# Last feed-forward stage: expert weights applied ahead of the down product, products and routing issued further ahead

**Profile.** The page is one execution under the profiler, slowest core; times in us unless marked ns, Lnnn a source line. Parts: engine busy times, 40 slices in busy tenths (PEclk is TensorE's granted clock), DMA queues, the critical chain, the costliest instruction groups (busy, mean ns, idle before and its releaser), DMA issues. The chain is left out here.

```text
span 2929.0 us, 66821 instructions
## 1 busy us (share of the span) xinstructions
PE 2663.7 (91%) x21272; PEld 2298.5 (78%) x21272; DVE 2054.1 (70%) x6491; ACT 1440.5 (49%) x4129; POOL 570.9 (19%) x1034
## 2 busy tenths in 40 slices
PE   5999999998999899999998999968997886999786
PEld 5989888887888799999997999946664474666665
DVE  4888888886777477777776677756774325776798
ACT  3666666665555366666665323214544142555221
POOL 0000000000111000000000111146773035776111
PEclk9999999998999899999999999979997997999999
DMA  5000000002000344444444000046552925554001
GB/s 141 2 2 1 1 1 1 1 1 61 1 0 0 93 153 150 145 147 148 144 146 126 11 0 0 0 128 180 156 147 63 109 23 158 155 156 118 1 0 29
DMA packets 195808, 212.27 MB, mean 72 GB/s; under 512 B 12424, under 2 KB 179736, under 8 KB 194192
## 3 DMA queue, kind: packets, MB, share of 16 engines
q1 hardware_dynamic: 195600, 209.85, 26.6%
HBM read 109.16 MB, written 90.65 MB: 68 GB/s over the span
## 5 line engine op out<-in xcount | busy, mean ns | idle before, releaser
L138 POOL TENSOR_TENSOR hT<-hT 128x256 fp32r<-128x256 f32 x64 | 46.8, 731 | 1471.0 <-ACT hT L131 1471.0
L122 PE MATMUL bank<-hT,a_xA 128*128 128x256 f32 x768 | 228.2, 297 | 5.0 <-ACT a_p L459 2.8
L123 PE MATMUL bank<-hT,a_xA 128*128 128x256 f32 x768 | 217.4, 283 | 0.0
L124 PE MATMUL bank<-hT,a_xA 128*128 128x256 f32 x768 | 216.9, 282 | 0.0
L602 DVE TENSOR_REDUCE a_nmax<-bank 128x2 f32<-128x512 f32 x256 | 174.9, 690 | 57.9 <-PE bank L124 55.6
L1688 ACT ACTIVATE a_p<-bank 128x1024 f32<-128x1024 f32 (+1 forms) x256 | 193.4, 808 | 23.9 <-PE bank L1743 17.6
L1051 ACT ACTIVATE a_p<-a_p,a_nmax 128x256 f32<-128x256 f32 x256 | 128.1, 501 | 133.4 <-DVE a_nmax L1235 133.4
L480 ACT CAST a_xA<-bank 128x256 fp32r<-128x256 f32 x256 | 94.8, 372 | 200.4 <-PE bank L124 200.4
L1316 ACT ACTIVATE f_silu<-bank 128x512 f32<-128x512 f32 x128 | 76.5, 597 | 214.8 <-PE bank L124 214.7
L844 PE MATMUL bank<-arena,f_hidden 128*128 128x128 f32 x1024 | 172.0, 288 | 6.4 <-DVE f_acc L898 5.0
L781 ACT ACTIVATE f_hidden<-bank,arena 128x256 f32<-128x256 f32 x256 | 120.3, 472 | 114.9 <-PE bank L124 113.7
(11 more groups left out here) (290 smaller groups left out, 8419.0 us busy)
## 6 DMA issues: line engine op xcount, KB each, us to landing
pos_dram<-a_pos SPq DMA_DIRECT2D x128, 383.0 KB, 2.4
a_stack<-rows_dram SPq DMA_DIRECT2D x128, 320.0 KB, 4.1
rows_dram<-a_cut SPq DMA_DIRECT2D x192, 192.0 KB, 2.4
a_shifted<-pos_dram SPq DMA_DIRECT2D x128, 256.0 KB, 2.7
f_merged<-f_staged SPq DMA_DIRECT2D x16, 578.0 KB, 9.0
gate<-gates_dram SPq DMA_DIRECT2D x32, 256.0 KB, 10.5
arena<-in_task SPq DMA_DIRECT2D x4, 1156.0 KB, 8.5
x<-in_x SPq DMA_DIRECT2D x4, 512.0 KB, 8.4
```

Of the source, the lines that this page charges most:

```text
L122: pe.matmul(out, left[0], right[0], start=start, stop=False, skip_group_check=True)
L123: pe.matmul(out, left[0], right[1], start=False, stop=False, skip_group_check=True)
L124: return pe.matmul(out, left[1], right[0], start=False, stop=stop, skip_group_check=True)
```

**Timings so far.**

| | us |
|---|---|
| time, median of 3 | 2935.09 |
| profiled execution, its own time | 2930.82 |
| its span | 2929.0 |
| VectorE busy, 2848.5 to 2896.3 (47.8 us, four items) | 45.78 |
| TensorE busy, same stretch | 39.08 |
| ScalarE busy, same stretch | 11.67 |
| GpSimd busy, same stretch | 5.84 |
| start of the last item's last sum on VectorE | 2916.45 |
| start of the last row statistics | 2918.57 |

**Task.**

```python
def _L3_ffn_ref(hidden_states, router_w, w_gate, w_up, w_down, ws_gate, ws_up, ws_down):
    TOP_K = 6

    def _glu_mlp(x, wg, wu, wd):
        return jax.nn.silu(x @ wg) * (x @ wu) @ wd
    x = hidden_states.reshape(-1, D)
    scores = jax.nn.softmax(x @ router_w, axis=-1)
    topk_w, topk_idx = jax.lax.top_k(scores, TOP_K)
    g = jnp.einsum('td,edf->etf', x, w_gate)
    u = jnp.einsum('td,edf->etf', x, w_up)
    f_all = jnp.einsum('etf,efd->ted', jax.nn.silu(g) * u, w_down)
    picked = jnp.take_along_axis(f_all, topk_idx[:, :, None], axis=1)
    y = jnp.sum(picked * topk_w[:, :, None], axis=1).reshape(B, S, D)
    return y + _glu_mlp(hidden_states, ws_gate, ws_up, ws_down)
...
h = _layernorm(x, axis=-1) * (1 + cb) + sb
x = x + gb * _L3_ffn_ref(h, ...)
```

**Modification.** Each expert's weight now multiplies the hidden tile before the down product instead of the product after it. The hidden tile has the features of two experts on its partitions and the tokens along its columns, so the weights are needed in that layout: GpSimd splits the eight weights of a token into three bf16 parts whose sum is the weight, TensorE transposes them and spreads them over the partitions with a product with a 0/1 matrix, and ScalarE copies the result to SBUF. All five down products of an item are then summed in one PSUM bank, ScalarE copies the sum, and the down weights are stored without zeros. Gate and up products are issued three steps ahead of their down product on four banks, the shared expert comes first, norm and logits run two items ahead, the loop holds four items a lap, the row statistics that nothing reads after the last stage are gone, and each item is stored as soon as it is done.

```diff
@@ -373,7 +373,7 @@
     [("base", (1156,), P), ("task", (8, 1156), P), ("gw1_2", (P,), P), ("gb1", (1,), P), ("gw2", (P,), P),
      ("gb2", (1,), P), ("own", (16,), P)],
     ROPE_WEIGHTS[1],
-    [("gu", (5, 2, P), P), ("down", (4, 2 * P), P), ("shared", (P,), P), ("rw3", (8,), P)],
+    [("gu", (5, 2, P), P), ("down", (4, P), P), ("shared", (P,), P), ("rw3", (8,), P), ("chosen", (4, P), 24)],
 ]
 
 
@@ -701,7 +708,8 @@
         i = dve.match_replace(b["rest"][:, t, :], b["top"][:, t, :], b["probs"][:, t, :], 0.0)
     link(i, 5)
     before = at.shift(-at.per)
-    wait(dve, s["acc"], before.shift(-before.p - 1), acc_each)
+    if acc_each:
+        wait(dve, s["acc"], before.shift(-before.p - 1), acc_each)
     if transposed:
         wait(dve, s["cwT_mm"], at.shift(-2 * at.per), item=True)
     dve.tensor_tensor(b["cw"][:, r, :, 0:E], b["probs"][:, :, 0:E], b["rest"][:, :, 0:E], ALU.subtract).then_inc(s["cw"], 1)
@@ -2133,103 +2141,177 @@
 def ffn3(nc, d, k):
 
 
-    phase, PER, E, K = 7, 5, 8, 6
+    phase, PER, E, K, PARTS = 7, 5, 8, 6, 3
     n = k.norms
     w = weights(k, phase)
     with ExitStack() as ctx:
-        def sb(name, shape):
-            return ctx.enter_context(nc.sbuf_tensor("f3_" + name, shape, F32))
-
-        tanh = sb("tanh", [P, 2, T])
+        def sb(name, shape, dtype=F32):
+            return ctx.enter_context(nc.sbuf_tensor("f3_" + name, shape, dtype))
+
+        hT = sb("hT", [P, 4, T])
+        tanh = sb("tanh", [P, 4, T])
         gated = sb("gated", [P, 2, T])
         hidden = sb("hidden", [P, 2, T])
+        scaled = sb("scaled", [P, 2, T])
+        share = sb("share", [P, 2, 4, T])
         acc = sb("acc", [P, 2, NT, P])
+        rest = sb("rest_of_cw", [P, NT, E])
+        zero = sb("zero", [P, NT, E])
+        parts = sb("parts", [P, NT, PARTS, E], BF16)
+        partsT = sb("partsT", [PARTS * E, T], BF16)
+        chosen = sb("chosen", [PARTS * E, 4, P], BF16)
         b = router_tiles(nc, ctx, "f3_", E)
-        gu_ps, y_ps = k.banks[0:2], k.banks[2:4]
-        ht_ps, rt_ps = k.banks[4], k.banks[5]
-        names = ("chain", "var", "std", "rstd", "xn", "ht_mm", "ht", "rt_mm", "nmax", "rexp", "top", "cw", "cwT_mm",
-                 "gu_mm", "tanh", "gated", "hidden", "y_mm", "acc", "weighted", "added", "pads")
+        gu_ps, y_ps = k.banks[0:4], k.banks[4][:, 0:T]
+        ht_ps, rt_ps, share_ps = k.banks[5], k.banks[5], k.psum[:, 6 * 512:8 * 512]
+        partsT_ps = k.banks[5][:].bitcast(BF16)[0:PARTS * E, 0:T]
+        names = ("chain", "var", "std", "rstd", "xn", "ht_mm", "ht", "rt_mm", "nmax", "rexp", "top", "cw", "parts", "partsT_mm",
+                 "partsT", "share_mm", "share", "gu_mm", "tanh", "gated", "hidden", "scaled", "y_mm", "acc", "weighted", "added",
+                 "pads", "chosen", "zero")
         s = signals(nc, ctx, "f3_", names)
-        LAST, LEAD, LAG = PER - 1, 5, 2
+        LEAD, LAG = 2 * PER, 3
+
+        def wait_scaled(eng, at):
+
+            if at.real:
+                eng.wait_ge(s["scaled"], at.item * 4 + at.p)
 
         with nc.Block() as block:
+
+            @block.sync
+            def _(sp):
+                for i in range(NB):
+                    sp.wait_ge(s["added"], i + 1)
+                    sp.dma_start(k.out[i].rearrange("(t p) d -> p t d", p=P), n.x[:, i]).then_inc(k.stored, 16)
+                sp.wait_ge(k.stored, 16 * NB)
 
             @block.gpsimd
             def _(pool):
                 pool.wait_ge(k.gate_in[phase], 16 * GATE_PIECES)
-
-                def step(at):
-                    if at.real and at.p == LAST:
-                        residual_by_pool(pool, n, at, acc[:, at.s // PER % 2], k.gate[phase % 2], s["acc"], 4,
-                                         s["weighted"], s["added"])
-
-                walk(pool, PER, 2, LEAD, LAG, step)
+                pool.memset(zero[:], 0.0).then_inc(s["zero"], 1)
+                pool.wait_ge(s["zero"], 1)
+
+                def split(at):
+
+                    def link(i, m):
+                        i.then_inc(s["parts"], 1)
+                        pool.wait_ge(s["parts"], at.item * 4 + m)
+
+                    wait(pool, s["cw"], at, item=True)
+                    wait(pool, s["partsT_mm"], at.shift(-PER), item=True)
+                    c = b["cw"][:, at.s // PER % 2, :, 0:E]
+                    link(pool.tensor_tensor(parts[:, :, 0, :], c, zero[:], ALU.add), 1)
+                    link(pool.tensor_tensor(rest[:], c, parts[:, :, 0, :], ALU.subtract), 2)
+                    link(pool.tensor_tensor(parts[:, :, 1, :], c, parts[:, :, 0, :], ALU.subtract), 3)
+                    pool.tensor_tensor(parts[:, :, 2, :], rest[:], parts[:, :, 1, :], ALU.subtract).then_inc(s["parts"], 1)
+
+                def step(at):
+                    ni, pi = at.shift(PER), at.shift(-PER)
+                    if at.p == 1 and ni.real:
+                        split(ni)
+                    if at.p == 2 and pi.real:
+                        residual_by_pool(pool, n, pi, acc[:, pi.s // PER % 2], k.gate[phase % 2], s["acc"], 1,
+                                         s["weighted"], s["added"], item=True)
+
+                walk(pool, PER, 4, LEAD, LAG, step)
 
             @block.scalar
             def _(act):
                 std_of_rows(act, n, s["var"], s["std"])
 
                 def step(at):
-                    nx, ni = at.shift(1), at.shift(PER)
+                    nx, ni, i2, pi = at.shift(1), at.shift(PER), at.shift(2 * PER), at.shift(-PER)
                     if nx.real:
                         wait(act, s["gu_mm"], nx)
-                        wait(act, s["gated"], nx.shift(-2))
-                        act.activation(tanh[:, nx.ring(2), :], gu_ps[nx.ring(2)][:, 0:T], ACT.Tanh, scale=0.5
+                        wait(act, s["gated"], nx.shift(-4))
+                        act.activation(tanh[:, nx.ring(4), :], gu_ps[nx.ring(4)][:, 0:T], ACT.Tanh, scale=0.5
                                        ).then_inc(s["tanh"], 1)
-                    if at.p == 1 and ni.real:
-                        wait(act, s["ht_mm"], ni, item=True)
-                        wait(act, s["gu_mm"], at.shift(-2))
-                        modulated(act, k, phase, ni, ht_ps[:, 0:T], n.hT[:, (at.s // PER + 1) % 2, :], s["ht"])
-                    if at.p == 2 and ni.real:
-                        wait(act, s["nmax"], ni, item=True)
-                        wait(act, s["top"], ni.shift(-PER), 5, item=True)
+                    if at.p == 1 and pi.real:
+                        wait(act, s["y_mm"], pi.shift(4 - pi.p))
+                        wait(act, s["weighted"], pi.shift(-2 * PER), item=True)
+                        act.copy(acc[:, pi.s // PER % 2], y_ps.rearrange("p (t d) -> p t d", t=NT)
+                                 ).then_inc(s["acc"], 1)
+                    if at.p == 3 and i2.real:
+                        wait(act, s["ht_mm"], i2, item=True)
+                        wait(act, s["gu_mm"], at.shift(-PER))
+                        modulated(act, k, phase, i2, ht_ps[:, 0:T], hT[:, i2.s // PER % 4, :], s["ht"])
+                    if at.p == 4 and i2.real:
+                        wait(act, s["nmax"], i2, item=True)
+                        wait(act, s["top"], i2.shift(-PER), 5, item=True)
                         for t in range(NT):
                             i = act.activation(b["e"][:, t, :], rt_ps[:, t * E:(t + 1) * E], ACT.Exp,
                                                bias=b["nmax"][:, t:t + 1], accum_out=b["sums"][:, t:t + 1])
                         i.then_inc(s["rexp"], 1)
-
-                walk(act, PER, 2, LEAD, LAG, step)
+                    if at.p == 2 and ni.real:
+                        wait(act, s["partsT_mm"], ni, item=True)
+                        wait(act, s["share_mm"], at, 2, item=True)
+                        act.copy(partsT[:], partsT_ps).then_inc(s["partsT"], 1)
+                    if at.p == 4 and ni.real:
+                        wait_scaled(act, at.shift(-PER - at.p + 4))
+                        for h in range(2):
+                            wait(act, s["share_mm"], ni, 2, 1 - h, item=True)
+                            act.copy(share[:, ni.s // PER % 2, 2 * h:2 * h + 2, :],
+                                     share_ps[:, 512 * h:512 * (h + 1)].rearrange("p (c t) -> p c t", c=2)
+                                     ).then_inc(s["share"], 1)
+
+                walk(act, PER, 4, LEAD, LAG, step)
 
             @block.tensor
             def _(pe):
                 pe.wait_ge(k.weights_in[phase], 16 * weight_pieces(phase))
 
                 def step(at):
-                    nx, ni = at.shift(1), at.shift(PER)
-                    if nx.real:
-                        if nx.p == 0:
-                            wait(pe, s["ht"], nx, item=True)
-                        wait(pe, s["hidden"], nx.shift(-2))
+                    g, ni, i2, b1 = at.shift(2), at.shift(PER), at.shift(2 * PER), at.shift(-1)
+                    if g.real:
```

(179 more changed lines are left out.)

**After the run.** Slower: a run takes 0.6% more time than it did.

The kernel became slower: 2950.06 us (median of six runs, 2946.96 to 2953.61) against 2933.73 us before, ratio 1.006 with a 95% interval of 1.0047 to 1.0074. The profiled execution's span grew from 2929.0 to 2945.2 us, 16.2 us.

| stretch | before, us | after, us | difference |
|---|---|---|---|
| up to the sum of item 0 | 2740.83 | 2750.64 | +9.8 |
| item 0 to item 13 (13 items) | 155.50 | 171.67 | +16.2 |
| item 13 to item 15 | 20.12 | 17.44 | -2.7 |
| from there to the end | 12.55 | 5.45 | -7.1 |

What follows compares the result with a forecast made beforehand. The prediction took the weights' passage through five engines to bound the last stage at 13.3 us an item: 17 us more over thirteen items, about 4 us at the start, about 6 us off the end, hence 2950 us, range 2918 to 2972 us.

Steps and rivals of the forecast that it cites:

- the chain: Last stage: an item's weights pass through all five engines one after another, 7.4 us with handovers, while TensorE waits.
- The step that failed first: Last stage, each item: 7.4 us of weight handling plus 5.9 us of TensorE's own work, 13.3 us, 1.35 us more than before.
- GpSimd's split: Last stage: GpSimd splits the weights in four chained operations, each 0.206 us plus a link of about 0.18 us, 1.5 us.
- ScalarE's two copies: Last stage: after the exponentials ScalarE makes two copies of 128x512 at 0.589 us each, and only then the next tanh.
- hidden tile and maximum: Last stage: after the fourth down step VectorE makes a hidden tile and the maximum, 0.9 us.
- TensorE's part: Last stage: parts, three down steps, two gate and up steps, spreading, transposes and logits take TensorE 5.9 us an item.
- the 10 or 10.2 us: Last stage: TensorE's whole work an item, which would set the pace if hidden tiles ran far enough ahead, ending near 2905 us.
- The step that failed second: Last stage: a fall of TensorE's clock in the new waits would add to the upper end; no size was given.
- the 17 us: Last stage: what thirteen items, each 1.35 us longer, were to add to the kernel's time.
- The start: Start of the last stage: longer than before, adding about 4 us.
- The end: End of the kernel: storing by item takes about 6 us off.
- VectorE no longer sets the pace: Last stage: without 14 scaled additions and with four multiplications of about 0.35 us, VectorE needs about 8.7 us an item.

**Why the prediction was right in its sum and wrong in its terms.**

The forecast was a slower kernel at 2950 us, and 2950.06 us was measured. Its reason was a chain: the routing weights of an item pass through VectorE, ScalarE, GpSimd and TensorE one after the other (it said five engines; these four take part), so that TensorE stands and waits in every item. The trace shows this chain and these waits. But the chain made no item longer than before, and falls of TensorE's clock, which the sum left out, cost about what the forecast had put on the chain. That the sum hit the measured time is luck.

**Main cause of the loss: TensorE's granted clock falls to half in the loop.** The 13 items from the first item's sum to that of the fourteenth took 171.67 us, against 155.50 us before; the longer start (9.8 us) and the shorter end (9.8 us in two parts) cancel. In each item TensorE stands 1.1 us for ScalarE's copy of the summed bank and 2.0 us for the three bf16 parts of the weights from GpSimd. In 7 of the 13 items its granted clock falls to 0.50, the 1.2 GHz level, within 1.3 us after the wait for the parts. An item then takes 13.3 to 15.0 us in place of 11.7 us. With the same order and the waits filled with products that nobody reads, the clock stayed at 1.00, the 13 items fell from 171.67 to 152.36 us, and the kernel took 2927.3 us. The 19.3 us exceed the whole loss of 16.3 us. The Trainium skill (TensorE: Matmul & The Clock Gate, What's actually happening) says that the slow clock is the resting state and that activity lifts it; these two runs agree, 0.88 without and 1.00 with the filling products.

**The step that failed first: 13.3 us an item for the chain and TensorE's own work, against 11.98 us before.** At full clock it was 11.8 us: 6.8 us where 7.4 us had been summed for the chain, and 5.0 us where 5.9 us had been summed for TensorE. In the chain, GpSimd's split took 1.17 us (1.5 us forecast), ScalarE's two copies 0.94 us (1.18 us), hidden tile and maximum 0.65 us (0.9 us); the routing was longer, 1.76 us (1.6 us). The error in TensorE's part is one of reading. A group of four products for gate and up shows a duration of 1.03 us, but the next group on TensorE starts 0.86 us after it (2851.19 to 2852.05 us), and down groups shown with 0.61 and 0.69 us are followed after 0.44 and 0.52 us (2853.81 to 2854.25, 2852.42 to 2852.94 us). The shown end of one group overlaps the start of the next; sums go by starts. The base was off too: 11.98 us is a mean over five items, of which one took 12.85 us with a fall of the clock and four took 11.66 to 11.86 us. Two sums were slips: 13.3 less 11.98 is 1.32 us and not 1.35 us, and the terms of TensorE's whole work make 10.65 us, not the 10 or 10.2 us that were named; an undisturbed item keeps TensorE busy for 8.62 us.

**The step that failed second: the clock, left out of the sum and named only as something that could add to the upper end.** Before the change it fell in 3 of the 13 items, the granted clock over them was 0.97, and TensorE had waits for the hidden tile of up to 1.9 us; after it fell in 7 and was 0.88. So the 17 us that the forecast put on the chain were really 19.3 us of clock less 3.1 us, by which the 13 items at full clock are shorter than before (152.36 against 155.50 us). Those 3.1 us are about what the three falls had cost before: the three items took 12.84 us on the mean and the other ten 11.70 us, which makes 3.4 us by estimate. With the clock held, the changed loop is as fast as the old one was without its falls.

**The chain does set the length of an item, as forecast.** With ScalarE's two copies moved ahead of the exponentials, undisturbed items took 10.67 us, 1.0 us less. As the clock then fell in 10 of 13 items, that kernel still took 2943.9 us. With the copies moved and the waits filled it took 2914.7 us, below the 2932.2 us of the kernel before on the same chip.

**The start: forecast 4 us longer, measured 9.8 us to the first item's sum**, of which 0.55 us arose ahead of the stage. Before, the first gate and up products started at 2725.50 us. After, TensorE's order puts them behind the transposes of the first parts:

```profile
2730.42 0.39 PE L2275 MATMUL bank<-ident_bf,f_parts 128*24 128x128 bf16 x2 [3.89 <-POOL f_parts L2205]
...
2730.74 2.08 PE L2269 MATMUL bank<-f_hT,arena 128*128 128x256 f32 x4
```

The first tanh follows at 2734.89 us, 7.3 us later than before (2727.59 us). Of the other 2.5 us, 1.3 us pass from the end of the first item's last down products (2749.32 us) to the copy of their sum (2750.64 us), which stands on ScalarE behind the next item's exponentials and copies. Where the rest arises stays open.

**The end: forecast 6 us less, measured 7.1 us less.** The last store holds 128 KB and lands in 1.8 us (median of the 16). The two last items gave another 2.7 us that no term held. Nearly all of it lies in the last one, which has no later item to prepare: 6.06 us from sum to sum in place of 8.66 us.

**Not seen: the wait of 1.1 us for the copy of the summed bank.** All down products of an item share one bank, so the next item's wait until ScalarE has copied it, and that copy stands behind the exponentials and the two copies of the spread weights. With these two copies moved ahead the wait was gone, with one bank still. It does not lengthen the undisturbed item, since TensorE then still reaches the parts 2.0 us too early. No fall of the clock began behind it before the wait for the parts, and without it the clock fell more often; whether it matters to the clock stays open.

**VectorE no longer sets the pace, as forecast.** It was busy for 7.9 us of an undisturbed item of 11.8 us; the forecast had 8.7 us, with each new multiplication at 0.35 us, which took 0.495 us on the mean. The stage left its bound on VectorE and found one in waits between engines.

**What to carry to other kernels.**

When work is taken off the pacing engine, trace the chain of waits that is left once around the loop, and sum it by starts, not by shown durations, since pipelined groups overlap. Then ask how much of the loop TensorE will stand idle. If waits of 1 to 2 us come in every lap, work out the time once more with its later work at the lower clock; here that was the whole loss, though waits of up to 1.9 us had brought 3 falls in 13 items before, in place of 7. Filling such waits with products that nobody reads tells what the clock costs from what the waits cost. Where one engine copies results that are already there behind a step that must wait for others, turn the two around: it took 1.0 us off each lap here where TensorE's clock held, and most of the gain was lost where it fell.

**What was not expected of the hardware.**

Less waiting did not mean a higher clock. Over 13 items the changed kernel waited 40.3 us (26.5 for parts, 13.8 for the copy) and had 0.88 of the clock. With the copies moved ahead it waited 26.4 us, in one wait an item of up to 2.2 us, and had 0.81, with falls in 10 of 13 items in place of 7. The kernel before waited 24.7 us, in waits of up to 1.9 us, and had 0.97, with falls in 3. What decides whether such a wait ends in a fall stays open. In the filled kernel the clock held through the remaining waits of up to 0.4 us, in the kernel with both edits through waits of up to 1.0 us. TensorE's waits in the 13 items (us in total, times, longest), first before the change, then the two of the changed kernel, then the one of the kernel with both edits:

```profile
PE bank L2226 <- DVE f_hidden L2254: 24.7, 15, 1.9
```

```profile
PE bank L2275 <- POOL f_parts L2205: 26.5, 13, 2.2
PE bank L2308 <- ACT f_acc L2231: 13.8, 13, 1.1
```

```profile
PE bank L2283 <- POOL f_parts L2205: 9.4, 13, 1.0
```
